# Attention's front in another order: the second half's embedding behind the key projections, scores of tiles 0 and 1 ahead of the values

### What does this kernel compute?

```python
x_gate = g * tanh(softplus(g)); x = (x_gate * x_inner) @ W3_w.T + W3_b    # embedding
h = pos_encoding(x)
n = (h - mean) / sqrt(var + eps)                                         # layer norm
q, k, v = einsum('bsx,xAnh->Abnsh', n, qkv)                              # 8 heads of 64
a = (q + q_bias) @ k.T * scale + relative_causal_reshape(q @ emb.T * scale) + mask
h = h + (softmax(a) @ v) @ out_w + out_b
```

### What does the change do?

TensorE's second embedding, which stood ahead of all projections, goes behind the eighth (the last of the keys); three more filler matmuls stand ahead of the first projection. The scores of tiles 0 and 1 go from behind the tenth projection to behind that embedding. The first half's projections 6 to 11 get other banks (0, 1, 5, 6, 7, 5), the second half's turned tokens bank 4 in place of bank 7, and the waits for free banks follow. VectorE takes the key copies ahead of the second half's statistics, and the value copies between statistics, norm and split. ScalarE copies the second embedding amid the scores of tile 0.

```diff
--- before.py
+++ after.py
@@ -62,7 +62,7 @@
 
 def qkv_bank(n):
 
-    return (0, 1, 2, 3, 5, 6)[n % 6] if n < 12 else 4 + n % 4
+    return (0, 1, 2, 3, 5, 6, 0, 1, 5, 6, 7, 5)[n] if n < 12 else 4 + n % 4
 
 
 def tower(nc, x_cols, tok_w, tok_eps, qkv_w, pos_w, small, consts, moe0, moe0_b1, moe0_b2, moe1, rel_dram, comb_dram, out):
@@ -450,7 +450,7 @@
                     act.activation(k_emb[:, np_, 8:B].rearrange("p b i -> p (b i)"), bank[qkv_bank(n)][:], ACT.Copy)\
                         .then_inc(S["k_ready"], 1)
 
-            def copy_scores(t):
+            def copy_scores(t, amid=None):
 
                 both = banks[:, 2 * (t % 2):2 * (t % 2) + 2].rearrange("p b (n s j) -> p b n s j", n=NP, s=2)
                 act.wait_ge(S["scores_full"], t + 1)
@@ -458,6 +458,8 @@
                     act.wait_ge(S["rel_out", t % NREL], 16 * (t // NREL))
                 act.activation(pos_sb[:, t % NREL].rearrange("p (b n) c -> p b n c", b=2), both[:, :, :, 1], ACT.Copy)\
                     .then_inc(S["pos_ready"], 1)
+                if amid is not None:
+                    amid()
                 if t >= NS:
                     act.wait_ge(S["probs_turned"], t - NS + 1)
                 act.activation(score[:, t % NS].rearrange("p n b j -> p b n j"), both[:, :, :, 0], ACT.Copy)\
@@ -470,16 +472,14 @@
 
             turned_hi(0, 7, slice(0, HALF))
             act.wait_ge(S["in_small"], 16)
-            copy_q(0, (0,))
-            copy_embed(1)
-            copy_q(0, (1, 2, 3))
+            copy_q(0, range(NP))
             act.activation(wg_hi[:], sml[:, WG0:WG0 + E0], ACT.Copy).then_inc(S["gate_w_hi"], 1)
             for e in range(2):
                 act.wait_ge(S["in_raw", e], 16)
                 act.activation(w_hi[e][:], raw[e][:], ACT.Copy).then_inc(S["w_hi"], 1)
-            copy_scores(0)
+            copy_scores(0, amid=lambda: copy_embed(1))
             copy_scores(1)
-            turned_hi(1, 7, slice(HALF, TOK))
+            turned_hi(1, 4, slice(HALF, TOK))
             copy_scores(2)
             copy_q(1, (0, 1))
             copy_scores(3)
@@ -696,7 +696,9 @@
                         w = slice(8 * P, 12 * P)
                         last = three(bank[qkv_bank(n)][:], xt_hi[:, x_], xt_lo[:, x_], qw_hi[:, w], qw_lo[:, w])
                     last.then_inc(S["qkv_full"], 1)
-                    for tile in ({9: (0, 1)}, {1: (3,), 8: (4,), 9: (5,), 11: (6,)})[c].get(m, ()):
+                    if n == 7:
+                        embed(1)
+                    for tile in ({7: (0, 1)}, {1: (3,), 8: (4,), 9: (5,), 11: (6,)})[c].get(m, ()):
                         scores(tile)
 
             def qkv_bank_free(n):
@@ -707,17 +709,14 @@
                         pe.wait_ge(S["ln_out"], TH)
                     if n == 5:
                         pe.wait_ge(S["emb_ready"], 1)
-                    if n >= 6:
-                        wait_item(n - 6)
+                    if n >= 6 and n != 10:
+                        wait_item({6: 0, 7: 1, 8: 4, 9: 5, 11: 8}[n])
                 else:
                     m = n - 12
                     if m == 0:
-                        pe.wait_ge(S["h_ready"], 2)
-                        pe.wait_ge(S["ln_out"], NT)
-                    elif m == 3:
                         pe.wait_ge(S["xt_lo"], 2)
                     else:
-                        wait_item({1: 10, 2: 11}[m] if m < 4 else n - 4)
+                        wait_item({1: 11, 2: 9, 3: 10}[m] if m < 4 else n - 4)
 
             def wait_item(n):
 
@@ -738,7 +737,7 @@
                 pe.wait_ge(S["k_ready"] if c else S["k_ready_dve"], 4)
                 if t == 0:
                     pe.wait_ge(S["emb_ready"], 1)
-                for item in {0: (6, 7), 1: (8, 9)}.get(t, ()):
+                for item in {0: (6, 7), 1: (2, 3)}.get(t, ()):
                     wait_item(item)
                 if t >= 2:
                     pe.wait_ge(S["pos_ready"], t - 1)
@@ -758,11 +757,11 @@
             last.then_inc(S["emb_full"], 1)
             keep_busy(2, 7)
             turn(0, 0, 7, xn)
-            keep_busy(2, 0)
-            embed(1)
+            keep_busy(5, 0)
             project(0)
-            pe.wait_ge(S["xt_lo"], 1)
-            turn(0, 1, 7, xn)
+            pe.wait_ge(S["h_ready"], 2)
+            pe.wait_ge(S["ln_out"], NT)
+            turn(0, 1, 4, xn)
             scores(2)
             project(1)
 
@@ -1142,9 +1141,6 @@
             turned_lo(0, 7, slice(0, HALF))
             dve.wait_ge(S["emb_full"], 1)
             dve.tensor_copy(k_emb[:, :, B], bank[6][:, 0:NP * L].rearrange("p (n v) -> p n v", n=NP)).then_inc(S["emb_ready"], 1)
-            embed_stats(1)
-            dve.wait_ge(S["h_ready"], 2)
-            norm_apply(0, 1, embedded)
 
             def probs_of(t):
                 return score[:, t % NS].rearrange("p n b j -> p (n b) j")
@@ -1172,8 +1168,8 @@
                 dve.wait_ge(S["prob_sum"], t + 1)
                 dve.reciprocal(srow[:, 2, t], srow[:, 1, t]).then_inc(S["prob_rsum"], 1)
 
-            def copy_v(c):
-                for t in range(2 * c, TH):
+            def copy_v(c, some):
+                for t in some:
                     n = 12 * c + 2 * NP + t
                     dve.wait_ge(S["qkv_full"], n + 1)
                     dve.tensor_copy(v_sb[:, c * TH + t], bank[qkv_bank(n)][:]).then_inc(S["v_ready"], 1)
@@ -1182,8 +1178,13 @@
                 dve.wait_ge(S["qkv_full"], NP + np_ + 1)
                 dve.tensor_copy(k_emb[:, np_, 0:8].rearrange("p b i -> p (b i)"), bank[qkv_bank(NP + np_)][:])\
                     .then_inc(S["k_ready_dve"], 1)
-            copy_v(0)
-            turned_lo(1, 7, slice(HALF, TOK))
+            embed_stats(1)
+            copy_v(0, (0,))
+            dve.wait_ge(S["h_ready"], 2)
+            norm_apply(0, 1, embedded)
+            copy_v(0, (1, 2))
+            turned_lo(1, 4, slice(HALF, TOK))
+            copy_v(0, (3,))
             for t in range(2):
                 add_rel(t)
                 row_max(t)
@@ -1193,7 +1194,7 @@
             add_rel(2)
             row_max(2)
             shift(2)
-            copy_v(1)
+            copy_v(1, (2, 3))
             dve.wait_ge(S["gate_w_hi"], 1)
             dve.tensor_tensor(wg_lo[:], sml[:, WG0:WG0 + E0], wg_hi[:].bitcast(F32), ALU.subtract).then_inc(S["gate_w_lo"], 1)
```

### Where does the old version spend its time?

How to read it: one execution, slowest core, us unless ns; L and a number is a source line. 1 busy time by engine, 2 the same in 40 slices (tenths; PEclk the granted TensorE clock), 3 DMA queues, 4 the chain that set the end, 5 groups by cost and what they waited for, 6 DMA issues and landing times.

```text
span 216.0 us, 4264 instructions
## 1 busy us (share of the span) xinstructions
PE 199.9 (93%) x1490; PEld 154.4 (71%) x1495; DVE 157.4 (73%) x365; ACT 129.1 (60%) x233; POOL 78.9 (37%) x76
## 2 busy tenths in 40 slices
PE   7998999998577999999999999999999898789993
PEld 2357876766467887778888888888888663479973
DVE  4399752887997599978777777777786869984323
ACT  5154847879548686686867676767665243564520
POOL 0009790034535102862625354443533304650000
PEclk9999999999999999999999999999999999999998
DMA  5999618957840000243323232311110000000003
GB/s 155 333 363 273 270 27 165 179 119 154 158 184 0 3 0 0 70 135 81 115 74 124 95 100 63 132 40 60 24 74 0 0 3 2 0 3 0 0 0 97
DMA packets 28065, 19.83 MB, mean 92 GB/s; under 512 B 23696, under 2 KB 25040, under 8 KB 27920
## 3 DMA queue, kind: packets, MB, share of 16 engines
q1 hardware_dynamic: 28048, 19.61, 32.3%
HBM read 15.90 MB, written 3.70 MB: 91 GB/s over the span
## 4 chain that ended last, share of the span: by engine, by line
PE 72%; DVE 18%; DMA 4%; issue 2%; POOL 2%; ACT 1%; SPq 0%; DVEq 0%; ACTq 0%
PE banks L626 17%; PE banks L627 17%; PE banks L628 17%; PE banks L640 3%; PE banks L988 3%; PE banks L650 3%; DMA rel_dram<-pos_sb 2%; PE banks L751 2%; PE banks L1010 2%; PE banks L807 2%; DMA rel_sb<-rel_dram 1%; DVE xn L1119 1%; DVE score L1155 1%; PE banks L634 1%; DVE stats L1105 1%
## 5 line engine op out<-in xcount | busy, mean ns | idle before, releaser
L527 ACT ACTIVATE banks<-banks,b 128x512 f32<-128x512 f32 x64 | 40.4, 662 | 16.4 <-PE banks L628 14.0
L1225 DVE TENSOR_TENSOR hid_lo<-banks,hid_hi 128x512 fp32r<-128x512 f32 x64 | 40.9, 681 | 0.0
L1234 DVE CAST hid_hi<-banks 128x512 fp32r<-128x512 f32 x32 | 21.9, 686 | 14.2 <-ACT banks L527 14.2
L329 POOL TENSOR_TENSOR w_lo<-raw,w_hi 128x1024 fp32r<-128x1024 f32 x8 | 19.2, 2408 | 23.8 <-ACT w_hi L538 23.8
L347 POOL TENSOR_TENSOR acc<-acc,scaled 128x512 f32<-128x512 f32 x15 | 19.4, 1294 | 18.5 <-DVE scaled L1274 18.4
L626 PE MATMUL banks<-xt_hi,w_hi 128*128 128x512 f32 x64 | 25.8, 402 | 0.0
L628 PE MATMUL banks<-xt_hi,w_lo 128*128 128x512 f32 x64 | 25.4, 397 | 0.0
L627 PE MATMUL banks<-xt_lo,w_hi 128*128 128x512 f32 x64 | 25.4, 396 | 0.0
L626 PE MATMUL banks<-hid_hi,w_hi 128*128 128x512 f32 x64 | 25.2, 394 | 0.0
L627 PE MATMUL banks<-hid_lo,w_hi 128*128 128x512 f32 x64 | 25.2, 394 | 0.0
L628 PE MATMUL banks<-hid_hi,w_lo 128*128 128x512 f32 x64 | 24.9, 389 | 0.0
(11 more groups left out here) (199 smaller groups left out, 411.0 us busy)
## 6 DMA issues: line engine op xcount, KB each, us to landing
raw<-moe SPq DMA_DIRECT2D x8, 512.0 KB, 5.0
comb_bc<-comb_dram SPq DMA_DIRECT2D x8, 512.0 KB, 4.4
m<-moe SPq DMA_DIRECT2D x1, 2060.0 KB, 9.9
rel_dram<-pos_sb SPq DMA_DIRECT2D x8, 256.0 KB, 3.3
rel_sb<-rel_dram SPq DMA_DIRECT2D x16, 128.0 KB, 3.4
x_in<-x_cols SPq DMA_DIRECT2D x2, 512.0 KB, 6.6
rel_dram<-pads SPq DMA_DIRECT2D x4, 256.0 KB, 6.9
qw<-qkv_w SPq DMA_DIRECT2D x1, 768.0 KB, 8.6
```

The costliest lines, as they stand in the source:

```text
L329: pool.tensor_tensor(w_lo[j][:], raw[j][:], w_hi[j][:].bitcast(F32), ALU.subtract)\
L527: act.activation(bank[ft][:], bank[ft][:], ACT.Silu, bias=b1[j][:, ft:ft + 1]).then_inc(S["silu"], 1)
L1225: dve.tensor_tensor(hid_lo[:, c, ft], bank[ft][:], hid_hi[:, c, ft].bitcast(F32), ALU.subtract)\
L1234: dve.tensor_copy(hid_hi[:, c, 2 * pair + 1], bank[2 * pair + 1][:]).then_inc(S["h_hi"], 1)
```

### How long did it take before?

| | |
|---|---|
| Time, median of 3 runs | 217.83 us (217.4 to 218.04) |
| Profiled execution, its time / its span | 217.84 us / 216.0 us |
| TensorE (PE) busy, matmuls | 199.9 us, 93% |
| TensorE weight loads (PEld) | 154.4 us, 71% |
| VectorE (DVE) | 157.4 us, 73% |
| ScalarE (ACT) | 129.1 us, 60% |
| GpSimd (POOL) | 78.9 us, 37% |
| Granted TensorE clock, mean | 0.997 |

### What was predicted before the run?

TensorE was taken to bound the kernel, the start of the second half's projections setting the end. 217.83 us plus 0.89 us for the embedding entering, minus 0.33 us gained, gave 218.4 us, range 217.6 to 219.1 us.

### Faster or slower?

Slower: a run takes 0.57% more time than it did.

| | before | after |
|---|---|---|
| Median time | 218.18 us (17 runs) | 219.54 us (17 runs) |
| Lowest to highest | 216.86 to 220.19 us | 218.79 to 221.62 us |
| Profiled execution, time / span | 217.84 / 216.0 us | 219.07 / 217.2 us |

The ratio after to before is 1.0057, 95% interval 1.0037 to 1.0078: the change costs about 1.24 us of 218.18 us (0.8 to 1.7 us). The two medians lie 1.36 us apart; the ratio, here and for the experiments, is not their quotient, and the cost is taken from the ratio. The 217.83 us in the table of before came from the first three of these runs.

What follows compares the result with a forecast made beforehand.

Steps and rivals of the forecast that it cites:

- the late start: TensorE, second half's projections: transposes at 32.7 us instead of 32.15 us put them at about 34.7 us, 0.55 us late.
- just in time: Norm: its four steps end at about 32.7 us, when TensorE's projections and scores also end, so it adds nothing.
- The first projection can start only 0.33 us earlier: TensorE's first projection: start at about 21.15 us, as the low part is done at 21.05 us; gain only 0.33 us.
- The embedding's 0.89 us enter the row of projections: TensorE, behind the eighth projection: the moved second embedding adds 0.89 us; projections and scores end at 32.7 us.
- Nothing behind is won back: Behind the second half's projections: tile 4 is waited for, not tile 0; VectorE's other work there also hangs on those projections.
- The delay passes to the end one for one: From the second half's projections through tile 4's scores, DRAM and addition: their start sets the end, 0.89 - 0.33 us added.
- The rival that I named: Queue to DRAM: earlier rows shorten tile 4's trip, VectorE's 0.96 us wait vanishes, 217.1 us; over 0.3% faster given 0.13.

### Why was the prediction right in direction and too small?

I forecast 218.4 us (217.6 to 219.1 us), 0.57 us above the first median of before, with nearly equal chances for no change and for slower. Measured was 219.54 us, 1.14 us above the forecast and outside the range. 0.35 us of that miss is the median of before itself, which came out at 218.18 us over 17 runs. The rest is the change itself: its ratio of 1.0057 is a cost of 1.24 us, where my sum had 0.56 us.

The main cause: the second half's projections start 0.81 us later, at 34.97 in place of 34.16 us, because the moved embedding takes 0.89 us of TensorE's unbroken row and wins only 0.37 us ahead of it, and the turn of the second half and the start behind it came another 0.17 and 0.12 us late. The kernel before, with nothing moved and only four filler matmuls that start these projections at 34.97 us too, took 219.78 us, ratio 1.0054. With embedding and scores both put back in TensorE's order, and the rest of the change kept, the ratio was 1.0006 (0.9978 to 1.0035).

The step that failed is the late start: I had it at 0.55 us, with the norm "just in time" at no cost, and it measured 0.81 us. What lies between these 0.81 us and the 1.24 us of the ratio is not settled.

| Kernel | Second half's projections start (one profile each) | Later than before | Ratio (95% interval) | Ratio if passed on one for one | From that start to the end of tile 5's addition |
|---|---|---|---|---|---|
| before | 34.16 us | | | | 22.28 us |
| after | 34.97 us | 0.81 us | 1.0057 (1.0037 to 1.0078) | 1.0037 | 22.68 us |
| before with fillers | 34.97 us | 0.81 us | 1.0054 (1.0027 to 1.0081) | 1.0037 | 22.95 us |
| after, embedding back in front | 35.47 us | 1.31 us | 1.0054 (1.0022 to 1.0086) | 1.0060 | 22.45 us |
| after, scores of tiles 0 and 1 back | 35.29 us | 1.13 us | 1.0048 (1.0019 to 1.0077) | 1.0052 | 22.20 us |
| after, both back | 34.75 us | 0.59 us | 1.0006 (0.9978 to 1.0035) | 1.0027 | 22.23 us |

Every interval holds the ratio of a delay passed on one for one, that of the change only at its lower edge. The starts come from one profile each and scatter by some 0.2 us: in the four kernels with the embedding in front, the first projection started between 21.41 and 21.68 us (21.48 us before).

Point by point:

- *The first projection can start only 0.33 us earlier, because it also needs the first half's low part.* Right: 0.37 us (21.11 us). VectorE ended that part at 21.06 us, against 21.05 us before.
- *The embedding's 0.89 us enter the row of projections.* Right. The chain counts 0.89 us for it. There it fills a wait that the scores' new place makes: with the embedding back in front alone, TensorE stood still 0.88 us for the last key copy, and the ratio was 1.0054. I did not see this wait in the prediction. With the scores alone back the ratio was 1.0048. Each move alone keeps the loss; only with both back did the ratio fall, to 1.0006, though that kernel's projections still started 0.59 us later than before.
- *The norm is done just in time.* This step failed by 0.17 us. I had the norm's end, about 32.7 us, right (32.74 us), but left no time from VectorE's result to TensorE's start. The turn, which transposes the normed tiles, started at 32.84 us, 0.40 us behind the start of the last matmul where the pace is 0.23 us. The profile records no wait there; that it was the norm is inferred from all four kernels with the later norm, where the turn starts 0.10 us behind the norm's end (32.74, 33.23, 32.52 and 33.06 us) and up to 0.36 us behind the pace. It is that late because it stands behind the first value copy. Where that copy came earlier, in the kernels with the scores behind the tenth projection, the norm waited for ScalarE's copy of the embedding instead. "Just in time" from numbers read to 0.1 us was no basis for a zero.
- *The second half starts 0.55 us late.* Mis-sized, measured 0.81 us: -0.37 + 0.89 + 0.17 = 0.69 us up to the turn, and 0.12 us more from turn to first projection (2.13 against 2.01 us). The kernel with only fillers has 2.02 us, all four kernels with the second half's turned tokens in another PSUM bank and the later norm 2.13 or 2.14 us. Some 0.09 us of the 0.12 us lie between the end of VectorE's split and the first projection, 0.15 us after (34.82 to 34.97 us) against 0.06 us before; why is open, as no run changes the bank alone.
- *Nothing behind is won back.* Right, and nothing was saved by the earlier scores of tiles 0 and 1.
- *The delay passes to the end one for one.* This is the term whose size is not settled. In the two profiles, 0.78 us at tile 4's scores became 0.58 us at the end of its addition, and 1.21 us at the end of tile 5's, which waited for a read of 4.86 us. I had named tile 4 as the one waited for; after, it is tile 5, whose read is issued behind the write of tile 6. The profile of the kernel with only fillers did the same, with a read of 5.10 us. The trips scatter from profile to profile: the last column of the table is 22.20 to 22.95 us, longest with nothing moved and the read of 5.10 us, and shorter than before (22.28 us) with the scores alone back. So the profiles do not tie the growth to the change. The interval of the change, 0.8 to 1.7 us, holds both 0.81 us passed on as it is and a cost of 1.2 us. That the delay grows on its way is seen in profiles and not shown by the times.

The rival that I named was that earlier rows of tiles 0 to 3 shorten tile 4's trip, so that VectorE's wait vanishes and the kernel gains. From tile 4's scores to its addition it did take less, 9.66 us after against 10.40 us before, but it took 9.64 us too with only the fillers, where no rows come earlier. So the earlier rows are not what shortened it. VectorE's wait shrank from 0.96 to 0.22 us because VectorE came to that addition 0.78 us later, and the kernel gained nothing.

### What carries over to other kernels?

A piece of work that stands where its engine has to wait anyway costs only what it reaches beyond that wait: here 0.37 us for a piece of 0.89 us. Before moving it into a stretch without gaps, look for the second wait behind the first, and count the whole piece as lost. When two moves go together, see what each leaves open: consumers put right behind their producers' last item need filler for the last copy (0.88 us here), so the fair comparison is with both undone. A pure delay of the same size in the unchanged kernel is a cheap test of whether one late start explains it all.

### What did the runs show of the hardware?

VectorE's addition of two SBUF tiles, 0.69 us when undisturbed, did not run beside a GpSimd operation that had already begun: it was recorded longer, and ended 0.54 or 0.55 us behind GpSimd's end. GpSimd's timeline of the kernel after:

```profile
33.88 4.71 POOL L329 TENSOR_TENSOR w_lo<-raw,w_hi 128x1024 fp32r<-128x1024 f32 x2
...
51.67 1.44 POOL L340 TENSOR_TENSOR score<-score,srow 128x512 f32<-128x512 f32 x1 [1.17 <-DVE srow L1169]
```

GpSimd's second operation ended at 53.11 us, VectorE's addition of 52.43 us at 53.66 us. The first line is the weights' low parts, which the change moved from 27.73 to 33.88 us because they stand behind GpSimd's wait for the second half's statistics. They end at 38.59 us, and the addition of tile 0 that began at 37.31 us took 1.82 us:

```profile
37.31 1.82 DVE L1151 TENSOR_TENSOR score<-score,rel_sb 128x512 f32<-128x512 f32 x1 [1.89 <-DMA rel_sb<-rel_dram]
```

By the Trainium skill, SBUF — State Buffer, section "SBUF: two separate sides", VectorE with two SBUF inputs and GpSimd share a pair of ports as an exclusive lock, and whoever starts first holds it for its whole instruction. These traces agree with that. The split at 34.13 us, which has one input in PSUM, took its usual 0.69 us while the weights' low parts ran. The lock also shows the other way round, in the same kernel:

```profile
55.04 1.44 POOL L340 TENSOR_TENSOR score<-score,srow 128x512 f32<-128x512 f32 x1 [1.93 <-DVE srow L1169]
...
68.14 1.04 POOL L340 TENSOR_TENSOR score<-score,srow 128x512 f32<-128x512 f32 x1
```

The first began under a VectorE operation with two SBUF inputs (54.88 to 55.57 us), the second under none; GpSimd's times in a profile are rough. Time spent blocked is not shown as idle time but as a long instruction. The two long additions, 1.13 us and 0.54 us over 0.69 us, account for the 1.6 us by which VectorE's busy time rose. At tile 0 the delay reached no further than tile 1's addition, at 40.50 us against 40.31 us before: ahead of the value copies behind, VectorE waited 0.57 us for TensorE in both profiles. At tile 4 it took up the time in which the kernel before had waited for DRAM: GpSimd ended at 52.33 us there, and the data came by 52.39 us. After, tile 5's addition waited 0.62 us for its own read, so a shorter addition of tile 4 would not have started it sooner.

The trips through DRAM on these chains took between 3.1 and 5.1 us, and which of them is long changes from profile to profile: the write of tile 4 took 4.72 us before and 4.39 us with only the scores back, the read of tile 5 took 4.86 us after, 4.63 us with the embedding in front, 4.42 us with both back and 5.10 us with the fillers.
